# Normalisation two tiles ahead, quarter weight gathers and early loads for the output stage in a fused Mamba-2 and mixture-of-experts layer

**Profiler page.** How to read it: one execution, slowest core, us unless ns; L and a number is a source line. 1 busy time by engine, 2 the same in 40 slices (tenths; PEclk the granted TensorE clock), 3 DMA queues, 4 the chain that set the end, 5 groups by cost and what they waited for, 6 DMA issues and landing times. The chain is left out here.

```text
span 2862.0 us, 43401 instructions; the slowest of 8 cores (2800.7 to 2862.0 us)
## 1 busy us (share of the span) xinstructions
PE 2478.8 (87%) x13892; PEld 1173.6 (41%) x13892; DVE 1273.2 (44%) x1962; ACT 1065.3 (37%) x1826; POOL 341.5 (12%) x367
## 2 busy tenths in 40 slices
PE   4677889798999988986889999898998843999999
PEld 2444444344444444442334444343443421444443
DVE  3443553343333233236675565455665721333331
ACT  3444333333433333334665555454554510000000
POOL 0000011111121111111221111111110010000000
PEclk9778999999999999996899999899999976999998
DMA  9331252666364365246675365554725177444431
GB/s 203 108 114 71 52 122 67 137 121 136 86 139 105 94 127 116 83 106 149 162 178 129 79 152 105 112 106 110 147 82 104 36 199 148 168 156 136 159 121 41
DMA packets 172913, 340.88 MB, mean 119 GB/s; under 512 B 56760, under 2 KB 122552, under 8 KB 156696
## 3 DMA queue, kind: packets, MB, share of 16 engines
q0 software_dynamic: 53344, 156.34, 29.8%
q1 hardware_dynamic: 112824, 180.19, 19.0%
q10 hardware_dynamic: 6528, 1.57, 0.3%
HBM read 880.53 MB, written 96.50 MB: 341 GB/s over the span
## 5 line engine op out<-in xcount | busy, mean ns | idle before, releaser
L871 PE MATMUL psumAll<-xnTb,wx 128*128 128x512 bf16 x2176 | 490.1, 381 | 2.1 <-PEq L452 2.1
L1939 PE MATMUL psumAll<-wo,ygc 128*128 128x512 bf16 x1536 | 344.7, 387 | 46.0 <-DVE acc L1900 46.0
L1487 PE MATMUL psumAll<-wzs,xnTb 128*128 128x512 bf16 x1536 | 349.0, 380 | 12.5 <-DVE early L1690 12.5
L871 PEld LDWEIGHTS psumAll<-xnTb,wx 128*128 128x128 bf16 x2176 | 211.7, 98 | 250.0 <-issue 8.3
L1534 PE MATMUL psumAll<-wbuf,early 128*128 128x512 bf16 x1248 | 306.1, 390 | 9.1 <-DMA wbuf<-wdn,wi 9.1
L853 PE MATMUL psumAll<-wbuf,upbuf 128*128 128x512 bf16 x1248 | 303.0, 399 | 0.0
L1016 DVE SCALAR_TENSOR_TENSOR cacc<-psumAll,convw_s,cacc 128x1023 f32<-128x1023 f32 (+2 forms) x204 | 260.7, 1278 | 11.1 <-DVE cacc L1016 0.5
L1939 PEld LDWEIGHTS psumAll<-wo,ygc 128*128 128x128 bf16 x1536 | 151.4, 99 | 238.0 <-issue 83.6
L1443 POOL DMA_INDIRECT wbuf<-wdn,wi x152 | 155.4, 1022 | 707.1 <-PE psumAll L1534 687.7
L1487 PEld LDWEIGHTS psumAll<-wzs,xnTb 128*128 128x128 bf16 x1536 | 144.3, 98 | 173.6 <-issue 16.0
L1690 DVE SCALAR_TENSOR_TENSOR early<-early,psumAll 128x512 bf16<-128x512 f32 x96 | 66.0, 688 | 282.1 <-ACT early L1580 262.2
(11 more groups left out here) (224 smaller groups left out, 2841.8 us busy)
## 6 DMA issues: line engine op xcount, KB each, us to landing
ys<-yst SPq DMA_DIRECT2D x156, 128.0 KB
wx<-wx POOLq DMA_DIRECT2D x34, 512.0 KB
xt<-x SPq DMA_DIRECT2D x16, 1024.0 KB, 7.5
xg<-xgst SPq DMA_DIRECT2D x64, 256.0 KB
early<-xg SPq DMA_DIRECT2D x32, 512.0 KB
ygt<-ygs SPq DMA_DIRECT2D x128, 128.0 KB
ygc<-ygt SPq DMA_DIRECT2D x16, 1024.0 KB, 8.4
acc<-x SPq DMA_DIRECT2D x16, 1024.0 KB, 6.7
```

The source lines that it names most:

```text
L871: m = e.matmul(pb[conv_bank(n, b2)][:, :], wx[j % 3][:, k * 128:(k + 1) * 128], self.xnT[:, k, t0:t0 + 512], start=(k == 0), stop=(k == KT ...
L1487: m = e.matmul(pb[0][:, :], self.xnT[:, j, c * CH:(c + 1) * CH], wz[fs % 2][:, j * 512:(j + 1) * 512], start=(j == 0), stop=(j == KT - 1))
L1939: m = e.matmul(pb[n % 4][:, :], ygc[t % 3][:, j * 128:(j + 1) * 128], wo_block(s, j), start=(j == 0), stop=(j == 31))
```

**Starting point.**

- median of 3 runs: 2842.08 us (2838.41 to 2863.81)
- profiled execution, its own time: 2863.81 us
- its span, slowest core: 2862.0 us (cores: 2800.7 to 2862.0)
- TensorE matmul busy: 2478.8 us, 87%
- VectorE busy: 1273.2 us, 44%
- ScalarE busy: 1065.3 us, 37%
- GpSimd busy: 341.5 us, 12%
- DMA moved: 340.88 MB, mean 119 GB/s
- mean granted TensorE clock, by core: 0.927 to 0.935

**Task.**

```python
# per sequence: x is [2048, 2048]
xn = layernorm(x)
# branch 1: Mamba-2 block
z, xBC, dt = split(xn @ in_proj_w.T)          # 4096, 4352, 64 columns
xBC = silu(causal_conv4(xBC) + conv_b);  X, B, C = split(xBC)
y = ssd_scan(X * dt, A * dt, B, C) + X * D    # 64 heads of 64, state 128
y = rmsnorm(y) * silu(z) * norm_w
a = y @ out_proj_w.T                          # 4096 -> 2048
# branch 2: mixture of 8 experts, top 2 per token
h = silu(xn @ Wup[e].T + bup[e])              # 2048 -> 1024
f = sum over the two experts of score * (h @ Wdown[e].T + bdown[e])
out = x + a + f
```

**Change tried.** Five things. In `phase1` statistics and normalisation run two tiles ahead, and the bf16 cast of the next tile stands before the eviction of the small product; the x load is issued ahead of the two stores. In `phase2` the up weights are gathered in quarters, each with a semaphore of its own, and the up product waits for the quarters in turn. The waits for x stores move from the end of `phase2` into `phase3`. In `phase3` ScalarE issues the decay loads, which SyncE issued. And `ygc` of tile 0 and the gathers of `ya` and `yb` for tile 0 are issued at item 117 of the scan, into the buffer that held z weights; `ygc[2]` and `scoT` take buffers of the scan. The output weight slices 1 to 3 are loaded in `phase4`, as before.

```diff
@@ phase1, SyncE
-            for t in range(NTT + 1):
-                if t < NTT:
-                    e.wait_ge(s_hi, t + 1)
-                    e.dma_start(self.xnr_h[t * 128:(t + 1) * 128, :],
-                                hi[t % 2][:, :]).then_inc(s_hst[t % 2], 16)
+            for t in range(NTT):
                 if t + 3 < NTT:
                     e.wait_ge(s_ap, t + 1)
                     e.dma_start(xt[t % 3][:, :], self.x_h[(t + 3) * 128:(t + 4) * 128, :]
                                 ).then_inc(s_x[t % 3], 16)
...
+                e.wait_ge(s_hi, t + 1)
+                e.dma_start(self.xnr_h[t * 128:(t + 1) * 128, :],
+                            hi[t % 2][:, :]).then_inc(s_hst[t % 2], 16)
+                if t >= 2:
+                    store_z(t - 2)
@@ phase1, VectorE (cast_hi, sub_lo, evict_hi hold the old instructions)
             stats(0)
+            nb(0)
+            stats(1)
+            cast_hi(0)
+            nb(1)
...
             for t in range(NTT):
-                if t + 1 < NTT:
-                    stats(t + 1)
-                e.wait_ge(s_ap, t + 1)
...
-                e.tensor_copy(hi[b][:, :], xnf[b][:, :]).then_inc(s_hi, 1)
-                if t + 1 < NTT:
-                    nb(t + 1)
...
+                sub_lo(t)
+                if t + 2 < NTT:
+                    stats(t + 2)
+                evict_hi(t)
+                if t + 2 < NTT:
+                    nb(t + 2)
                 if t + 1 < NTT:
+                    cast_hi(t + 1)
                 if t >= 1:
                     small(t - 1)
@@ phase1, ScalarE
-            lnexp(0)
-            apply(0)
+            for t in range(2):
+                lnexp(t)
+                apply(t)
             for t in range(NTT):
-                if t + 1 < NTT:
-                    lnexp(t + 1)
-                    apply(t + 1)
+                if t + 2 < NTT:
+                    lnexp(t + 2)
+                    apply(t + 2)
@@ phase2, GpSimd
-            for b in range(2):
-                e.wait_ge(s_xst[b], 16 * 32)
...
-                    if u >= 1:
-                        c, g = divmod(u - 1, 2)
-                        if c + 1 < NBLK:
-                            e.wait_ge(s_um, u)
-                            up_weights(g, c + 1)
                     if h == 0 and b + 2 < NBLK:
                         rows(b + 2)
+                    if b + 1 < NBLK:
+                        e.wait_ge(s_uk, u + 1)
+                        up_weights(2 * h, b + 1)
+                        e.wait_ge(s_um, u + 1)
+                        up_weights(2 * h + 1, b + 1)
@@ phase2, TensorE
-                e.wait_ge(self.s_wl[h], 16 * (b + 1))
...
-                for k in range(KT):
-                    m = e.matmul(bank[:, :], xT[b % 2][:, k * 128:(k + 1) * 128],
-                                 wbuf[h][:, k * 512:(k + 1) * 512],
-                                 start=False, stop=(k == KT - 1))
-                m.then_inc(s_um, 1)
+                for kh in range(2):
+                    e.wait_ge(self.s_wl[2 * h + kh], 16 * (b + 1))
+                    for k in range(8 * kh, 8 * kh + 8):
+                        m = e.matmul(bank[:, :], xT[b % 2][:, k * 128:(k + 1) * 128],
+                                     wbuf[h][:, k * 512:(k + 1) * 512],
+                                     start=False, stop=(k == KT - 1))
+                    m.then_inc(s_um if kh == 1 else s_uk, 1)
@@ phase3, SyncE
-                if k + 3 < NI:
-                    load_decay(k + 3)
...
+                if k == LATE:            # LATE = 7 * NCH + 5
+                    e.wait_ge(s_zm, 5 * NCH)
+                    for b in range(3):
+                        e.wait_ge(s_ygst[b], 16 * len(range(b, 7 * NCH + 1, 3)))
+                    e.dma_start(self.ygc0, self.ygt_h[0]).then_inc(self.s_ygc[0], 16)
@@ phase3, GpSimd
+            for b in range(2):
+                e.wait_ge(self.s_xst[b], 16 * 32)
...
+                if k == LATE:
+                    e.wait_ge(s_zm, 5 * NCH)
+                    for b in range(4):
+                        e.wait_ge(s_ys[b], 16 * (NDU // 4))
+                    self.gather_rows(e, slot, 0, self.ya0, self.yb0)
@@ phase3, ScalarE
+                if k + 3 < NI:
+                    self.load_dl(e, k + 3)
+                    self.load_dr(e, k + 3)
@@ phase4, SyncE
-            e.dma_start(ygc[0][:, :], self.ygt_h[0]).then_inc(s_yg[0], 16)
-            e.dma_start(scoT[:, :].rearrange("e (t c) -> e t c", t=NTT),
+            e.dma_start(ygc[1], self.ygt_h[1]).then_inc(s_yg[1], 16)
+            e.dma_start(scoT.rearrange("e (t c) -> e t c", t=NTT),
                         self.scoh_h.rearrange("(t e) c -> e t c", t=NTT)).then_inc(s_sc, 16)
+            e.dma_start(acc[0][:, :], self.x_h[0:128, :]).then_inc(s_x[0], 16)
+            e.dma_start(ygc[2], self.ygt_h[2]).then_inc(s_yg[2], 16)
             for t in range(1, 3):
-                e.dma_start(ygc[t][:, :], self.ygt_h[t]).then_inc(s_yg[t], 16)
-            for t in range(3):
                 e.dma_start(acc[t][:, :], self.x_h[t * 128:(t + 1) * 128, :]
@@ phase4, GpSimd
             e.dma_start(wo[1][:, :], self.wo_h[1]).then_inc(self.s_wo[1], 16)
...
-            rows(0)
             rows(1)
             for s in range(2, 4):
                 e.dma_start(wo[s][:, :], self.wo_h[s]).then_inc(self.s_wo[s], 16)
```

More of the change, by code:

```diff
@@ L79, in build @@
         self.wdt_h = self.din("wdt", [128, KT * NH])
-        self.wup_h = [self.din(f"wup{h}", [EXP * 128, WROW // 2]) for h in range(2)]
+        self.wup_h = [self.din(f"wup{q}", [EXP * 128, WROW // 4]) for q in range(4)]
         self.wdn_h = [self.din(f"wdn{q}", [EXP * 128, WROW // 4]) for q in range(4)]
@@ L130, in build @@
         self.s_wx = [self.sem(f"wx_loaded{b}") for b in range(3)]
-        self.s_wl = [self.sem(f"weights_loaded{h}") for h in range(2)]
+        self.s_wl = [self.sem(f"up_weights_loaded{q}") for q in range(4)]
         self.s_wd = [self.sem(f"down_weights_loaded{q}") for q in range(4)]
@@ L150, in build, with w_piece @@
         p12.close()
+        self.late = self.sb("late", [128, KT * 512], BF16, mid, side="right")
+        self.ygc0 = self.late[:, 0:I4]
+        self.ya0, self.yb0 = [self.late[:, I4 + b * D:I4 + (b + 1) * D] for b in range(2)]
         self.phase3()
         xns.close()
+        self.phase4()
         mid.close()
-        self.phase4()
         self.stack.close()
         return self
-    def wd_piece(self, q):
+    def w_piece(self, q):
         return self.wbuf[q // 2][:, (q % 2) * (WROW // 4):(q % 2 + 1) * (WROW // 4)]
@@ L189, in scan_inputs @@
         self.s_hd = [self.sem(f"hd_loaded{b}") for b in range(2)]
+        self.s_xst = [self.sem(f"x_stored{b}") for b in range(2)]
+        self.s_ygc = [self.sem(f"ygc_loaded{b}") for b in range(3)]
+        self.s_ya = [self.sem(f"ya_gathered{b}") for b in range(2)]
+        self.s_yb = [self.sem(f"yb_gathered{b}") for b in range(2)]
     def load_cols(self, e, fs):
@@ L219, in load_z, with gather_rows @@
                     ).then_inc(self.s_zl[k % 3], 16)
+    def gather_rows(self, e, last, t, ya, yb):
+        b = t % 2
+        for y, sem, c in ((ya, self.s_ya[b], t), (yb, self.s_yb[b], NTT + t)):
+            e.indirect_dma_start(y, None, self.ys_h,
+                                 bass.IndirectOffsetOnAxis(self.sli[:, c:c + 1], 0),
+                                 bounds_check=last, oob_is_err=False).then_inc(sem, 16)
     def load_h(self, e, b):
@@ L273, in sync, with store_z @@
                 e.dma_start(xt[t][:, :], self.x_h[t * 128:(t + 1) * 128, :]).then_inc(s_x[t], 16)
-            for t in range(NTT + 1):
-                if t < NTT:
-                    e.wait_ge(s_hi, t + 1)
-                    e.dma_start(self.xnr_h[t * 128:(t + 1) * 128, :],
-                                hi[t % 2][:, :]).then_inc(s_hst[t % 2], 16)
+            def store_z(t):
+                for j in range(2):
+                    n = 2 * t + j
+                    e.wait_ge(s_z, n + 1)
+                    e.dma_start(self.zs_h[t * 128:(t + 1) * 128, j * 512:(j + 1) * 512],
+                                z16[n % 4][:, :]).then_inc(s_zst[n % 4], 16)
+            for t in range(NTT):
                 if t + 3 < NTT:
@@ L282, in sync @@
                                 ).then_inc(s_x[t % 3], 16)
[L283 to L288, removed]
+                e.wait_ge(s_hi, t + 1)
[3 more added lines that the diff above has]
+                    store_z(t - 2)
+            store_z(NTT - 2)
+            store_z(NTT - 1)
             for b in range(2):
@@ L321, in small, with cast_hi, sub_lo, evict_hi @@
                 e.tensor_copy(smv[:, t, :], pb[7][:, 0:80]).then_inc(s_sme, 1)
+            def cast_hi(t):
+                b = t % 2
+                e.wait_ge(s_ap, t + 1)
+                if t >= 2:
+                    e.wait_ge(s_thi, 2 * (t - 1))
+                    e.wait_ge(s_hst[b], 16 * (t // 2))
```

(85 more changed lines are left out.)

21 lines of the change are left out of this document (1 added, 20 removed).

**Forecast.** The prediction took TensorE to bound the kernel where it is fed, so its idle time could be won: 60 + 25 + 20 + 10 = 115 us off 2842 gives 2727 us, range 2675 to 2785.

**Effect.** The kernel now needs 6.0% less time.

The changed kernel takes 2678.16 us (median of 4 runs, from 2676.51 us); the kernel before, run beside it, 2852.94 us (4 runs, from 2838.41 us). The ratio is 0.940, with a 95% interval of 0.933 to 0.948. Each of the two medians has in it one run that is longer at a lower granted clock on one half of the chip; the ratios and comparisons of this document leave such runs out.

The account below looks back on a forecast made before the run.

Parts of the forecast that it names:

- First stage, 60 us forecast: First stage: TensorE's waits for VectorE's cast, 83.2 us in 16 waits, nearly all of 64 us to go; taken as 60 us.
- fed steadily it may be granted more: First stage: TensorE, busy 26.34 of 40 us at a clock of 0.80, may get a higher clock; no separate size.
- the two-tile lead: First stage: statistics one tile further ahead, with the cast before the eviction, removes nearly all of 64 us of waits.
- Second stage, 25 us forecast: Second stage: TensorE's waits for up weights, 54.0 us in 15 waits, shortened by quarter gathers; taken as 25 us.
- The forecast's mechanism: Second stage: with quarters, products start on their first quarter and reloads start half a product earlier; together 25 us.
- the forecast's first step: Second stage: a half's product starts when its first quarter has landed; part of the 25 us, no size of its own.
- Scan, 20 us forecast: Scan: decay loads leave the SyncE queue, where they stood behind stores, for ScalarE's; waits of 39.3 and 19.0 us, gain 20.
- part of the wait is traffic that the move doesn't cure: Scan: some of the decay-row wait is traffic and stays after the move to ScalarE's queue; no size given.
- Output stage, 10 us forecast: Output stage: its start is a queue of loads; taking out 2 MB for tile 0 at 189 to 235 GB/s saves about 10 us.
- The way to the other side, 2900 us: Scan and first stage: ScalarE late about 1 us per 128 items, norm gains only 20 us, no traffic gain; slower, chance 0.02.

**Why the prediction was right in its total and where its terms were not.**

Forecast were 2727 us, from 2675 to 2785; measured are 2678.16 us, 3 us inside the low edge of that range. Faster was forecast and came, but of the 164 us by which the medians differ the forecast had 115: two terms were too small, by 36 and by about 25 us, and two too large, by 8 to 10 and by about 4. That the time fell inside the range is owed to its width and to these errors against each other, and so is in part luck. The main cause of the gain is one wait in the first stage: TensorE stood in each of 16 tiles until VectorE had copied out the small product that ended its last pass, taken the next statistics and cast the next tile. Moving that 0.24 us copy behind the cast, and nothing else, took the stage from 294 to 201 us and the kernel to 0.963 of its time; the whole change takes it to 0.940. The second cause, of about 50 us, is where GpSimd issues the gathers of up weights.

**First stage, 60 us forecast, 96 measured.** The reading of the wait was right: TensorE waited 82 us per core for the cast, 20.6 us now. What failed is the size, and the step that failed is "fed steadily it may be granted more", which got no term in the sum. Between 120 and 160 us TensorE's granted clock was 0.73 to 0.81 on the eight cores and is now 1.00 on all of them. Per tile the stage took 17.0 us and takes 10.0 with the copy moved; 4.3 of the 7 us are the wait, the other 2.7 are the same matmuls running faster. The sums over the stage agree: as a mean over the cores TensorE's time without work fell from 98 to 35 us, and its busy time, for the same matmuls, from 196 to 161. So about 60 us were the wait and 35 the clock. In a tile looked at on core 1 the granted clock was 1.00 up to the hole, in which TensorE was idle from 120.6 to 125.1 us, 0.50 from 124 to 130 us and 1.00 from 132 us; so its mean of 0.80 is a mix of the two levels, 1.2 and 2.4 GHz. The Trainium skill, "TensorE: Matmul & The Clock Gate", section "What's actually happening", says that the default state of the clock is throttled and that activity releases the throttle; the trace agrees, 0.80 with a 4.3 us hole in each tile and 1.00 without. The 0.73 of cores 2 and 3 is not such a mix alone: from 120 to 128 us core 2 was busy 7.79 of 8 us at 0.81. What held these two cores is not known; it made their first stage 10 us longer and the mean of the eight 2 to 3. The forecast also took the two-tile lead as part of the cure; it adds 5 us (201 to 197), together with the earlier x load.

**Second stage, 25 us forecast, about 50 measured.** The waits for up weights were read on one core, 54.0 us; over the eight cores they are 65.1, and the forecast took less than half of them. (Two cores of the changed kernel had a clock of 0.81 for 120 us of this stage; the other six gained 55 to 60 us.) The forecast's mechanism was also mostly wrong. It said that a product starts on its first quarter (measured with the product made to wait for both quarters: 2 us) and that reloads start half a product earlier. But the same diff moved the gathers in GpSimd's program. Before, the last reload of each slot was issued behind a load of `wx` that waits for a convolution product. Keeping halves and only moving their issue took the waits from 65 to 31 us, the stage from 1007 to 965 us in one profile each, and the mean core span over the compared executions from 2812 to 2763 us. With quarters at the new place it was 2754 us, and 2752 when a product also started on its first quarter. So the place gave about 50 of the 60 us. The quarters, with the reload that starts half a product earlier, gave 4 to 9, no more than single executions differ by, and the forecast's first step, the start on the first quarter, some 2. The rows at hand gave the size of the wait, but not why the loads came late; the lines of the diff that moved the issue were read as part of the quartering. The Trainium skill, "Perfetto Trace Analysis", section "DMA Optimizations", says that splitting transfers may let some start sooner and, if the DMA engines are generally idle, may finish the whole sooner. The DMA engines were busy 0.50 of this stage. The trace agrees in part: from halves to quarters in the new place the wait for weights falls from 30.8 to 16.0 us in one profiled execution each, which is less than the 34 us that the place alone took off, and the kernels' times hardly show it.

**Scan, 20 us forecast, 10 to 12 measured.** The waits for decay rows fell from 46 to 9 us, more than forecast. But TensorE's wait for ScalarE's eviction `yst` rose from 1 to 14 us, that for VectorE's `early` from 12.5 to 21.3, and with the waits for down weights 25 of 33 us came back, against the changed kernel with the decay loads on SyncE and the early loads for output tile 0 put back. On the slowest core ScalarE waited 27.9 us, in three waits of up to 13.7, for the stores of expert rows that free `yst`; but on the same core of the kernel before it was 22.4 us in four, and TensorE waited 0.8 us behind it, where it now waits 19.1. So why TensorE now waits there stays open. The forecast held that part of the wait is traffic that the move doesn't cure; 8.9 us of decay waits are left, and whether what came back elsewhere is that traffic isn't shown. The Trainium skill, "DMA: Bandwidth & Descriptors", section "Issuing engines are not separate DMA queues", says that loads issued by ScalarE, SyncE or GpSimd run on the same 16 DMA engines; the bytes moved are the same here, 340.88 and 340.93 MB, and what the other issuing engine changed is what stands ahead of the loads in its order. Which part of the 25 us is traffic, which is ScalarE's extra 250 issues and which comes from the early loads for output tile 0 was not separated. The whole part is about the size of the spread between runs of the same scan code (967 to 977 us); by the spans of three executions each, undoing these edits together with those of the output stage costs 13 us.

**Output stage, 10 us forecast, about 6 measured.** The forecast took the three early loads of tile 0 out of a queue that fills the DMA engines and counted their bytes at the queue's rate. The first `final` now comes 102.6 us after the last scan transpose, from 110.2 (109.6 with the loads put back), so the way was right and the size a little high. The start is held by the load of the x rows of tile 0 and then by the gather of `ya` for tile 2. That gather lands in the buffer of tile 0's rows, so GpSimd can issue it only when VectorE has added these, and VectorE waits with that for the x rows. Having tile 0's gathered rows early doesn't shorten this chain. On the slowest core it has 33.47 us of the first and 48.49 of the second.

```profile
2142.84 33.47 DMA acc<-x
...
2181.53 2.36 DVE acc L1934
...
2184.65 48.49 DMA late<-ys,sli
2233.30 2.36 DVE acc L1930
...
2238.03 0.75 DVE acc L1942
...
2238.91 50.41 PE psumAll L1981 x224
```

These are pieces of that chain in order of time (start, us, what). VectorE ends the preparation of tile 0 with the row at 2181.53, and the gather for tile 2 starts 0.76 us behind its end. VectorE multiplies the rows of tile 2 at 2233.30, the first `final` follows at 2238.03, and only then can TensorE go on past its four banks. TensorE works during 14.34 of the 49 us ahead of that, where in the kernel before it worked 2.66 of 45 us ahead of about the same point. In that time it can go no further than its banks, so the end hardly moves.

**The way to the other side, 2900 us.** The forecast named a slower outcome, with ScalarE late by 1 us in each of 128 scan items and only 20 us back in the first stage. These terms add up to 2842 + 128 - 20 = 2950 us, not 2900. Neither came. ScalarE didn't pace the normalisation: it is busy 33.18 of 40 us and TensorE all 40. In the scan the stage with its new issues is 10 us shorter than with them undone, together with the early loads.

**What to carry to other kernels.**

Look in each engine's program order for an instruction that waits for the end of another engine's pass and stands ahead of what that engine needs next. A copy of 0.24 us in the wrong place cost 7 us per tile in this kernel. Price the clock together with the wait: where the granted clock is well below full beside a wait that recurs in each tile, closing the wait also speeds up the work between, here by 2.7 us beside 4.3. When a diff splits a transfer and also moves its issue, the two are separate terms; the issuing engine's own waits show what stands ahead of it. Before a difference between two profiles is put down to an edit, compare the profiled executions with the others of the same kernel: here one profile was 21 us longer than its kernel's other executions, more than the 17 us that it seemed to show.

**What the runs showed that was not expected.**

With TensorE busy 39.8 to 40.0 of 40 us on all eight cores at once, the granted clock was 1.00 on each, in the first stage of the changed kernel. But in its second stage cores 6 and 7 had 0.81 from 300 to 420 us, TensorE busy 118.7 and 120.0 of these 120 us, while the other six had 1.00; in the first stage of the kernel before it was cores 2 and 3. What set it is not shown. It cost these cores some 20 us of work, so a stage of one profiled execution is read core by core before it is compared.

VectorE idles about 2.1 of 10.0 us per tile in the first stage with the copy moved (0.68 and 1.45 us ahead of two instructions), and TensorE works in 39.4 of 40 us at the full clock. So the next gain there is no longer in the order of VectorE's work: it would have to take work from TensorE.
